# Moving long operations of the unit fronts into the gaps between recurrence steps

**Profile.** The page is one execution under the profiler, slowest core; times in us unless marked ns, Lnnn a source line. Parts: engine busy times, 40 slices in busy tenths (PEclk is TensorE's granted clock), DMA queues, the critical chain, the costliest instruction groups (busy, mean ns, idle before and its releaser), DMA issues. The chain is left out here.

```text
span 695.6 us, 12640 instructions
## 1 busy us (share of the span) xinstructions
PE 628.9 (90%) x3603; PEld 343.3 (49%) x3607; DVE 470.2 (68%) x1518; ACT 369.6 (53%) x1008; POOL 252.4 (36%) x267
## 2 busy tenths in 40 slices
PE   6999999999999988999999978999877789878985
PEld 2664444544444434444534434354554567646754
DVE  7865775667835777875777876667772556675566
ACT  3445455456446456467456566645556546663560
POOL 5246232222231144332134423213610432554383
PEclk9999999999999999999999999999989899999998
DMA  8105478753685237545445620516312354652033
GB/s 302 54 1 188 160 251 258 249 182 96 200 315 178 92 117 227 202 153 173 153 152 182 203 90 1 208 25 105 86 40 59 107 123 121 159 156 84 32 115 99
DMA packets 91228, 99.06 MB, mean 142 GB/s; under 512 B 30478, under 2 KB 81774, under 8 KB 90734
## 3 DMA queue, kind: packets, MB, share of 16 engines
q10 hardware_dynamic: 45840, 46.40, 20.5%
q1 hardware_dynamic: 39950, 37.21, 18.2%
q0 software_dynamic: 5376, 14.69, 6.7%
HBM read 27.96 MB, written 64.03 MB: 132 GB/s over the span
## 5 line engine op out<-in xcount | busy, mean ns | idle before, releaser
L1867 POOL TENSOR_TENSOR hl<-scr,hh 128x512 f16<-128x512 f32 (+2 forms) x100 | 117.7, 1177 | 298.1 <-ACT hh L1260 295.4
L1290 ACT ACTIVATE RING<-zbuf 128x16 f32<-128x16 f32 x512 | 111.0, 217 | 168.4 <-DVE zbuf L1725 161.3
L710 PE MATMUL G<-xT,W 128*128 128x512 f16 (+2 forms) x600 | 146.2, 380 | 7.3 <-ACT scr L1249 4.6
L710 PE MATMUL U<-xT,W 128*128 128x512 f16 (+2 forms) x600 | 147.1, 382 | 0.0
L710 PE MATMUL Y<-hh,W 128*128 128x512 f16 x352 | 120.3, 383 | 14.9 <-POOL hl L1867 13.8
L1725 DVE TENSOR_TENSOR_SCAN zbuf<-gam,RING 128x32 f32<-128x32 f32 x282 | 76.7, 272 | 41.8 <-ACT RING L1290 39.9
L1737 DVE TENSOR_TENSOR scr<-scr,U 128x512 f32<-128x512 f32 (+2 forms) x100 | 67.3, 673 | 47.3 <-PE U L710 30.1
L710 PEld LDWEIGHTS G<-xT,W 128*128 128x128 f16 (+3 forms) x600 | 59.8, 102 | 72.9 <-issue 6.5
L710 PEld LDWEIGHTS U<-xT,W 128*128 128x128 f16 (+3 forms) x600 | 61.7, 103 | 69.0 <-issue 1.0
L1725 DVE TENSOR_TENSOR_SCAN zbuf<-C,RING 128x32 f32<-128x32 f32 x230 | 50.6, 220 | 49.6 <-ACT RING L1290 47.1
L1249 ACT ACTIVATE scr<-G 128x512 f32<-128x512 f32 (+2 forms) x100 | 58.8, 588 | 46.4 <-PE G L710 43.4
(11 more groups left out here) (199 smaller groups left out, 843.1 us busy)
## 6 DMA issues: line engine op xcount, KB each, us to landing
xrows<-zeros ACTq DMA_DIRECT2D x15, 1280.0 KB, 6.0
yrows<-zeros ACTq DMA_DIRECT2D x12, 1536.0 KB
stage<-weights SPq DMA_DIRECT2D x20, 384.0 KB
yrows<-scr POOLq DMA_DIRECT2D x48, 128.0 KB
yrows<-zeros ACTq DMA_DIRECT2D x3, 1408.0 KB
stage<-weights SPq DMA_DIRECT2D x14, 256.0 KB
parked<-RING SPq DMA_DIRECT2D x1, 3520.0 KB, 12.7
W<-parked SPq DMA_DIRECT2D x1, 3520.0 KB, 11.4
```

The source lines that it names most:

```text
L710: last = nc.tensor.matmul(bank_, w(wp), act(ap), start=start and n == 0, stop=stop and n == count - 1)
L1290: nc.scalar.activation(RING[:, (t + 1) % RING_T, ::2], zbuf[:, 1::2], ACT.Tanh).then_inc(state_done, 1)
L1867: nc.gpsimd.tensor_tensor(hl[rows, a, :], h32[a][rows, :], hh[rows, a, :], ALU.subtract)\
```

**Old kernel.**

- time, median of 3 runs: 692.08 us (690.83 to 695.29)
- profiled execution: its time, its span: 697.34 us, 695.6 us
- TensorE (PE) busy: 628.9 us, 90% of the span
- VectorE (DVE) busy: 470.2 us, 68%
- ScalarE (ACT) busy: 369.6 us, 53%
- GpSimd (POOL) busy: 252.4 us, 36%
- L1290 ACT, the tanh of a step, x512: 111.0 us, 217 ns each; idle before it 168.4 us, for DVE L1725 161.3 us
- L1725 DVE, the scan, x282 and x230: 272 ns and 220 ns each

**Reference program.**

```python
x = x + _L0_attn_ref(_layernorm(x)) + _L0_ffn_ref(_layernorm(x))
xn = _layernorm(x)
u = einsum('bsd,hd->bsh', xn, W_in) + b_in
def step(state, u_t):
    s = tanh(u_t + state * gamma + beta)
    return (s, s)
_, states = lax.scan(step, zeros, swapaxes(u, 0, 1))      # 512 steps
y_attn = swapaxes(states, 0, 1) @ W_out.T + b_out
scores = softmax(xn @ gate_weight.T); topk_w, topk_idx = top_k(scores, 2)
g = silu(einsum('th,efh->tef', xn, w_gate)) * einsum('th,efh->tef', xn, w_up)
y_ffn = sum_e cw[t, e] * einsum('tef,ehf->teh', g, w_down) + shared experts
x = x + y_attn + y_ffn
```

**Patch.** Long operations leave the block at a unit's front and stand in a gap, keyed (unit, step), behind that step. The four splits of block 1 go from the fronts of units 6 to 9 to units 1 to 4, those of block 2 from the fronts of units 21 to 24 to units 20 to 23; the head stands behind step 3 on ScalarE, the tail behind step 5 on VectorE. The copies of block 3's inputs, in pairs at the fronts of units 7 and 8, stand behind steps 0 and 2 of these units; the exponential goes from the front of unit 7 behind step 4 of unit 6; the rows' copy goes from the front of unit 5 behind its step 3, and both of GpSimd's row operations fall into unit 5. Which scans read gamma from PSUM is unchanged.

```diff
-            5: [("shared_add", (0, Y[0])), ("norm_turn", (7, Y[1])), ("rows", (3, 0))],
-            6: [("logits", (7, Y[1][1])), ("rows", (3, 1)), ("split_states", (1, 0))],
-            7: [("inputs", (3, 0, Y[1])), ("exp", (7,)), ("split_states", (1, 1))],
-            8: [("inputs", (3, 2, Y[1])), ("split_states", (1, 2))],
-            9: [("rank", (3, Y[1][1])), ("split_states", (1, 3))],
+            5: [("shared_add", (0, Y[0])), ("norm_turn", (7, Y[1]))],
+            6: [("logits", (7, Y[1][1]))],
+            7: [("inputs", (3, 0, Y[1]))],
+            8: [("inputs", (3, 2, Y[1]))],
+            9: [("rank", (3, Y[1][1]))],
...
-            21: [("split_states", (2, 0))],
-            22: [("split_states", (2, 1))],
-            23: [("split_states", (2, 2))],
-            24: [("split_states", (2, 3))],
...
+        UNIT_GAPS = {(5, 3): ("rows", (3, 0)), (5, 5): ("rows", (3, 1)),
+                     (7, 0): ("input_copy", (3, 0, Y[1][0])), (7, 2): ("input_copy", (3, 1, Y[1][1])), (6, 4): ("exp", (7,)),
+                     (8, 0): ("input_copy", (3, 2, Y[1][0])), (8, 2): ("input_copy", (3, 3, Y[1][1])),
+                     **{(1 + c, 3): ("states_head", (1, c)) for c in range(KH)},
+                     **{(1 + c, 5): ("states_tail", (1, c)) for c in range(KH)},
+                     **{(20 + c, 3): ("states_head", (2, c)) for c in range(KH)},
+                     **{(20 + c, 5): ("states_tail", (2, c)) for c in range(KH)}}
...
+        def unit_gap(u, gap, share):
+
+            name, args = UNIT_GAPS.get((u, gap), (None, ()))
+            if name in share:
+                share[name](*args)
...
             def inputs(j, c0, pair):
                 for c in range(c0, c0 + 2):
+                    input_copy(j, c, pair[c - c0])
+
+            def input_copy(j, c, bank_):
...
+            gaps = {"rows": rows, "input_copy": input_copy, "exp": exp, "states_head": split_states}
...
             def unit_step(u, i):
                 step(TICKS0, SLOTTED * u + i)
+                unit_gap(u, i, gaps)
...
+            in_front = {name: stage_ for name, stage_ in share.items() if name != "inputs"}
...
-                unit_front(u, share)
+                unit_front(u, in_front)
...
+                    unit_gap(u, i, {"states_tail": split_states})
...
+                for i in range(SLOTTED):
+                    unit_gap(u, i, {"rows": rows})
```

More of the change, by code:

```diff
@@ L1179, in inputs @@
                 for c in range(c0, c0 + 2):
[L1180 to L1187, removed]
+                    input_copy(j, c, pair[c - c0])
+            def input_copy(j, c, bank_):
+                act.wait_ge(u_done, KH * j + c + 1)
+                if j < 2 and c == 0:
+                    act.wait_ge(parked_out[j], 16)
+                if j >= 2 and c == 0:
+                    act.wait_ge(z_done, P * (j - 1))
+                nc.scalar.activation(inputs_of(j, c),
+                                     bank_[:, :].rearrange("p (b t) -> p b t", b=BATCH), ACT.Identity,
+                                     bias=ubias[:, c:c + 1], scale=1.0 / W_SCALE).then_inc(u_copied, 1)
             def split_states(j, c):
```

**Forecast.** The loop of scan on VectorE and tanh on ScalarE was taken as the bound, TensorE without slack. Terms: 2.8 + 5.4 + 2.8 - 1.4 - 2.8 = 6.8, about 7 us, from 692.08 to 685 us; 8 in 10 between 679 and 691.

**Effect.** Change in run time: -0.3%.

| | kernel before | changed kernel |
|---|---|---|
| time, median of 22 runs each | 693.2 us (690.83 to 695.57) | 691.03 us (686.59 to 693.89) |
| ratio | | 0.997, 95% interval 0.9956 to 0.9984 |
| profiled execution: its time, its span | 697.34 us, 695.6 us | 691.72 us, 690.0 us |

The change made the kernel 2.2 us faster; about 7 us were forecast (from 692.08 to 685 us).

What follows compares the result with a forecast made beforehand.

Steps and rivals of the forecast that it cites:

- units 5 to 9: Units 5 to 9: waits and splits removed, less the exponential's cost, were to gain 6.8 us.
- block 2's splits: Units 20 to 23: four splits moved from fronts into gaps were to give back 2.8 us.
- block 1's: Units 1 to 4: four splits landing there were to cost 0.7 us each, 2.8 us.
- The step that failed first: Unit fronts: a split there costs about 1.42 us a unit; in two gaps it still costs half, 0.7 us.
- TensorE's waits in units 7 and 8: Units 7 and 8: TensorE's waits of 3.45 and 1.99 us for VectorE go nearly whole, 5.4 us.
- two splits less: Units 6 and 9: each loses a split from its front, a gain of 2.8 us.
- the exponential in unit 6: Unit 6: the exponential now interrupts its steps, costing about 1.4 us.
- The case that was named against the forecast: Step loop: gap operations hold it fully, splits cost 1.42 us in units 1-4 and 20-23; 695 us; over 1% slower 0.07.
- Its second part: Units 7 and 8: TensorE's waits only move to other units, with a few us more of waits, towards 695 us.

**Why the prediction was wrong.**

**The main cause.** The kernel became 2.2 us faster (693.2 to 691.03 us) and not about 7 us, because two parts of the change work against each other. With the input copies, the exponential and the rows' copy alone moved into gaps, the kernel took 687.66 us, 0.9931 of before (0.9911 to 0.9952). Moving the splits gave back part of that: with everything moved the ratio was 0.997 (0.9956 to 0.9984), and with the splits alone moved it was 0.9998 (0.9971 to 1.0025). In the traces, against a second trace of the kernel before, the whole change takes 10.2 us off units 5 to 9, adds 5.7 us in units 0 to 4 and 1.8 us in units 20 to 23; with 0.1 us elsewhere that leaves 2.5 us, near the 2.2 us of the medians. Set against the prediction's terms, block 2's splits came out 4.6 us worse and block 1's 2.9 us worse, units 5 to 9 3.4 us better; that these errors partly cancel is luck.

**The step that failed first: a split in a front was priced at 1.42 us, and half of that was to be saved in gaps.** Block 2's four splits were to give 2.8 us; they cost 1.8 us (units 20 to 23 from 21.7 to 23.5 us; four traces with these splits in the fronts have 21.65 to 22.29 us, two with them in the gaps 23.50 us each). The price came from setting unit 21 beside unit 18; a unit's length runs to step 0 of the next unit, so that of unit 21 takes in the split in the front of unit 22. But unit 21 also adds two gathered rows on VectorE behind step 5, and unit 18 does not. Unit 19 of the kernel before adds too, and no split stands in the front of unit 20. Its adding on VectorE, then step 0 of unit 20 on ScalarE:

```profile
598.59 1.04 DVE L1665 SCALAR_TENSOR_TENSOR xres<-W,share_of,xres 128x256 f32<-128x256 f32 x2
```

```profile
599.80 0.22 ACT L1290 ACTIVATE RING<-zbuf 128x16 f32<-128x16 f32 x1 [0.88 <-issue]
```

Unit 19 took 5.01 us (594.79 to 599.80), unit 21 5.37 us. So most of the 1.42 us was the adding's, and the split in the front cost about 0.36 us (0.51 us in the second trace). That is an estimate, as unit 19 itself took 4.71 to 5.34 us over the traces; by it four splits had not 2.8 but at most about 2 us to give back, even if they had cost nothing in the gaps. The reason is that in a front the head cost almost nothing. VectorE's timeline of the kernel before, end of unit 21 (L1665 is the adding, L1630 the tail):

```profile
608.10 0.23 DVE L1725 TENSOR_TENSOR_SCAN zbuf<-gam,RING 128x32 f32<-128x32 f32 x1
608.24 1.03 DVE L1665 SCALAR_TENSOR_TENSOR xres<-W,share_of,xres 128x256 f32<-128x256 f32 x2
609.60 1.03 DVE L1630 SCALAR_TENSOR_TENSOR SH<-RING,SH 128x512 f16<-128x512 f32 x1 [0.32 <-issue]
610.55 0.21 DVE L1725 TENSOR_TENSOR_SCAN zbuf<-gam,RING 128x32 f32<-128x32 f32 x1
```

ScalarE's head ran from 608.48 to 609.56 us, so VectorE added rows from 608.24 beside it and stood idle for only 0.32 us until the head had ended. VectorE's timeline of the changed kernel, unit 21 (L1764 the gating, L1645 the tail, L1680 the adding):

```profile
600.94 0.23 DVE L1740 TENSOR_TENSOR_SCAN zbuf<-gam,RING 128x32 f32<-128x32 f32 x1 [0.28 <-ACT RING L1303]
602.09 0.34 DVE L1764 TENSOR_TENSOR scr<-scr,U 128x176 f32<-128x176 f32 x1 [0.93 <-ACT scr L1279]
602.35 0.22 DVE L1740 TENSOR_TENSOR_SCAN zbuf<-gam,RING 128x32 f32<-128x32 f32 x1
602.48 1.02 DVE L1645 SCALAR_TENSOR_TENSOR SH<-RING,SH 128x512 f16<-128x512 f32 x1
603.42 1.05 DVE L1680 SCALAR_TENSOR_TENSOR xres<-W,share_of,xres 128x256 f32<-128x256 f32 x2
604.38 0.22 DVE L1740 TENSOR_TENSOR_SCAN zbuf<-gam,RING 128x32 f32<-128x32 f32 x1
```

Now the head (1.04 us from 600.81) stands between steps 3 and 4, where VectorE has nothing but the gating, which waits 0.93 us for ScalarE's operation behind the head (L1279); then tail and adding run while ScalarE waits 1.82 us for its next step. The tail never moved in truth: behind step 5 and at the next front are the same place on VectorE but for the adding. With block 2's splits alone put back in the fronts, units 20 to 23 went from 23.5 to 21.7 us and the ratio to before from 0.997 to 0.9945 (0.9925 to 0.9965, which overlaps the former). With only the tail put back these units stayed at 23.1 us; with both halves behind step 5, where the head is beside nothing, they took 25.3 us.

**The second step: block 1's splits were priced at 2.8 us in units 1 to 4.** These rose by 5.7 us (21.5 to 27.2). In the kernel before (second trace) VectorE was busy 20.65 of the 26.81 us of units 0 to 4, against 19.42 of 36.95 us in units 5 to 9, so there is less idle time to hide a tail in. VectorE's timeline in the changed kernel at the end of unit 2 and the front of unit 3, where a sum is added into x (L1626), and GpSimd's at the same time:

```profile
502.78 0.22 DVE L1740 TENSOR_TENSOR_SCAN zbuf<-C,RING 128x32 f32<-128x32 f32 x1 [1.40 <-ACT RING L1303]
502.92 1.77 DVE L1645 SCALAR_TENSOR_TENSOR SH<-RING,SH 128x508 f16<-128x508 f32 x1
504.61 1.27 DVE L1626 TENSOR_TENSOR xres<-xres,Y 128x512 f32<-128x512 f32 x2
505.92 0.23 DVE L1740 TENSOR_TENSOR_SCAN zbuf<-gam,RING 128x32 f32<-128x32 f32 x1
```

```profile
502.72 1.15 POOL L1883 TENSOR_TENSOR hl<-scr,hh 120x512 f16<-120x512 f32 x1 [1.71 <-ACT hh L1273]
```

The last scan of unit 2 waited 1.40 us for a tanh behind the head, then tail and sum stood in a row, 3.0 us. Unit 2 alone went from 4.26 to 7.08 us, and in unit 3 six matmuls of TensorE that had waited 1.08 us for VectorE now waited 3.27 us. Whole splits in the fronts of units 2 to 5, tried in their stead, left units 1 to 4 at 27.0 us (one trace): the place is dear in either form. So block 1's splits, moved to units 1 to 4, cost about what they saved later: the kernel with block 1 moved and block 2 in fronts (0.9945) can't be told from the one with both in fronts (0.9931).

**The step that was right in kind, and too small.** Units 5 to 9 were to gain 6.8 us: TensorE's waits in units 7 and 8, 5.4 us, two splits less, 2.8 us, and 1.4 us back for the exponential in unit 6. These waits went, and the units gained 10.2 us (37.0 to 26.8). The largest pieces were unit 6 with the front of unit 7 (9.7 to 5.7 us) and unit 7 with the front of unit 8 (11.1 to 6.9 us): there copies and split, and in the first also the exponential, had stood in a row on ScalarE, and VectorE waited for the head. The page of waits of the kernel before, 500 to 545 us (engine, line, what it waited for: total, times, longest):

```profile
DVE SH L1630 <- ACT SH L1194: 12.2, 3, 6.9
```

In the changed kernel no such line stands in that stretch, though the scans' waits for the tanh rose from 2.3 to 10.0 us in it.

How TensorE's time divides can be read from windows over units 0 to 4 and units 5 to 9 (length, busy times of PE, PEld, DVE, ACT and POOL, granted clock, DMA share, GB/s), of the kernel before (second trace), then of the changed kernel:

```profile
485.40:512.21 26.81, 22.95 (x136) 14.54 (x134) 20.65 (x74) 13.95 (x47) 11.21 (x11) 0.94 0.27 70
512.21:549.16 36.95, 28.04 (x185) 17.81 (x185) 19.42 (x85) 23.62 (x62) 6.72 (x11) 0.82 0.21 55
```

```profile
487.96:520.51 32.55, 23.53 (x136) 14.27 (x134) 25.72 (x79) 16.73 (x51) 12.36 (x11) 0.95 0.23 57
520.51:547.27 26.76, 24.69 (x188) 16.97 (x188) 15.57 (x80) 19.73 (x58) 6.54 (x10) 0.87 0.28 76
```

In units 5 to 9 TensorE's idle time fell from 8.9 to 2.1 us, and its busy time from 28.0 to 24.7 us for nearly the same count of matmuls, at a granted clock of 0.87 against 0.82. In units 0 to 4 its idle time rose from 3.9 to 9.0 us. So over both stretches its waits moved more than they went: 12.8 us became 11.1 us. This is a count of TensorE's time; how much of the 10.2 us the clock caused was not separated.

**The other side.** The case that was named against the forecast, a gap holding the loop for its full time, is what happened to the splits: the four of block 1 cost 5.7 us in units 1 to 4, 1.43 us each. Its second part, that TensorE's waits only move to other units, came true in part: the waits of 3.45 and 1.99 us in units 7 and 8 went, and waits of 3.27 us in unit 3 and 2.95 us in unit 5 came. It did not make the kernel slower because units 5 to 9 gained more than forecast.

**What to carry to other kernels.**

Here a long operation that went from a block into a loop of two engines in turn was hidden only where the other engine had work of its own beside it; look at what ran beside it in the old place before calling that place costly. Price an operation by two stretches that differ in that operation alone. And take a second trace of the kernel before: here two traces of the same kernel differed by 5.6 us, more than twice the effect of the change.

**What the hardware showed unexpectedly.**

VectorE's tail became longer when it met a subtraction of GpSimd. In the changed kernel the tail that began at 502.92 us, inside GpSimd's 502.72 to 503.87, took 1.77 us against 0.99 to 1.03 us elsewhere; with the splits alone moved, the same tail took 1.78 us. The Trainium skill, page "SBUF — State Buffer", section "SBUF: two separate sides", says that a VectorE instruction with two SBUF inputs and a GpSimd instruction that reads SBUF take a shared port pair as a whole, so that the later one waits for the other's end. The trace agrees to within about 0.2 us, since from 503.87 the tail took 0.82 us more to its end. This is not what made units 1 to 4 long: with whole splits in the fronts of units 2 to 5 the tails took 1.00 to 1.03 us, and units 1 to 4 still 27.0 us.

TensorE ran at its lower level after long waits. In unit 3 of the changed kernel, behind 3.27 us without work, six matmuls took 1.94 us where they took 1.07 us in the kernel before, and the granted clock of that stretch was 0.50 of full speed, 1.2 GHz (the same columns as above):

```profile
508.60:510.70 2.10, 2.02 (x8) 1.18 (x8) 1.93 (x9) 1.50 (x4) 1.10 (x1) 0.50 0.07 16
```

In unit 5, behind 2.95 us without work, the granted clock between 520 and 530 us was 0.66 (1.2 GHz for part of the stretch, 2.4 GHz for the rest). So the wait in unit 3 was dearer than its own length, by the 0.87 us that the six matmuls took longer. With the splits alone moved they took 1.94 us too, behind 3.28 us without work; with the input copies, the exponential and the rows' copy alone moved they took 1.06 us, behind 1.24 us.
